# New call lists for every engine, decay rows kept once with one scan for each running sum, and a buffer of its own for the Newton product

## The edit

`D` keeps the decays of each weight set once (514 columns and a pad), `starts` is half as long, and `forward` and `backward` get an index k: one scan of 514 elements for each sum, where one of 1028 took both. So 16 scans become 32; the counts of `fs_ok` and `ys_ok` double (in `times_v`, `wkv_exp`, `make_D`, `make_turn`, `recip` too). The scan of the exponentials (k = 0) waits for `wkv_min` only. `tn` is a tensor of its own, and `forward` no longer waits for `rn_ok`. `HOME` gives other banks.

All five call lists are written anew. SP: the loads in another order (below); stores 1, 0, 3, 2, then 4 to 7. ACT: 25 table loads, 9 of them behind `features(3)` where there were 10, and behind `gate_h(3)` 4 where there were 5. PE: `gate_in(0, 1)` and `scores(0)` earlier, `weight_sums` behind `conv_turns(0, 1)`, `scores(2)` and two `log_decays` of batch 2 ahead of `ffn_up(1, 1)`, and more waits between the calls (on `vv_ok`, `zs_ok`, `dex_ok`, `wmean_ok`, `ty_ok`, `r2_ok`, `x2_ok`, `yzT_ok`, `U_ok`, `q2T_ok`). On POOL `first_turn` stands ahead of `own_times_v(0)`, `times_v(1)` ahead of `own_times_v(1)`. The lists of DVE for batches 0 to 2 and a part of the next are shown.

```diff
@@ -90,7 +89,7 @@
         ones = sb("ones", [P, P])
         tri = sb("tri", [P, P])
         late = sb("late", [P, P])
-        starts = sb("starts", [P, CT, T], BF16)
+        starts = sb("starts", [P, T], BF16)
         cols = sb("cols", [P, NR])
         condc = sb("condc", [TE, B])
         ctanh = sb("ctanh", [P, B])
...
@@ -125,12 +124,12 @@
         xb2 = xn[:].rearrange("p b a c -> p (b a) c")
         E = sb("E", [P, 2, 2, CT, TS])
         own = sb("own", [P, 2, 2, 2, CT * T])
-        D = sb("D", [P, 2, L + 1])
-        Fs = sb("Fs", [P, 2, L])
-        Ys = sb("Ys", [P, 2, L])
+        D = sb("D", [P, 2, CT * TS + 1])
+        Fs = sb("Fs", [P, 2, 2, CT * TS])
+        Ys = sb("Ys", [P, 2, 2, CT * TS])
         nd = sb("nd", [P, 2, 2, CT * T])
-        rd = Ys[:, 0, 0:2 * CT * T].rearrange("p (w t) -> p w t", w=2)
-        tn = Fs[:, 0, 0:2 * CT * T].rearrange("p (w t) -> p w t", w=2)
+        rd = Ys[:, 0, :, 0:CT * T]
+        tn = sb("tn", [P, 2, CT * T])
         rn = rd
         th = sb("th", [P, CT * T])
         uT = sb("uT", [P, 2, CT, T])
...
@@ -249,7 +248,7 @@
             return 0 if b == 0 else b + 1
 
         def d_rows(w):
-            return D[:, w, 0:L].rearrange("p (k c t) -> p k c t", k=2, c=CT)
+            return D[:, w, 0:CT * TS].rearrange("p (c t) -> p c t", c=CT)
 
         def own_e(b):
             return own[:, b % 2, :, 0, :]
...
@@ -307,28 +306,28 @@
 
             load_k(0)
             load_k(1)
+            load_b1()
+            load_inw()
+            load_x(3)
+            load_x(2)
+            load_b2()
+            load_x(0)
+            load_w2()
+            load_w1()
+            load_outw()
+            load_xT(0)
             load_x(1)
-            load_outw()
-            load_x(3)
-            load_xT(0)
+            load_xT(2)
+            load_k(2)
+            load_xT(3)
+            load_xT(1)
+            load_lnb()
             load_k(3)
-            load_inw()
-            load_w2()
-            load_k(2)
-            load_w1()
-            load_b2()
-            load_xT(3)
-            load_xT(2)
-            load_lnb()
-            load_x(0)
-            load_b1()
-            load_xT(1)
-            load_x(2)
             load_lng()
+            store(1)
             store(0)
-            store(1)
+            store(3)
             store(2)
-            store(3)
             store(4)
             store(5)
             store(6)
...
@@ -347,7 +346,7 @@
             def make_starts():
                 pool.memset(starts[:], 1.0).then_inc(starts_ok, 1)
                 pool.wait_ge(starts_ok, 1)
-                pool.memset(starts[:, :, 0:1], 0.0).then_inc(starts_ok, 1)
+                pool.memset(starts[:, 0:1], 0.0).then_inc(starts_ok, 1)
 
             def make_tri():
                 pool.memset(tri[:], 1.0).then_inc(tri_ok, 1)
...
@@ -372,8 +371,7 @@
             def first_turn():
                 pool.wait_ge(turn_ok, 2)
                 for w in range(2):
-                    last = pool.tensor_scalar(d_rows(w)[:, :, :, T], turn_d[:, w, :, 0].unsqueeze(1).broadcast_to(
-                        [P, 2, CT]), 1.0, None, ALU.mult)
+                    last = pool.tensor_scalar(d_rows(w)[:, :, T], turn_d[:, w, :, 0], 1.0, None, ALU.mult)
                 last.then_inc(Dt_ok, 1)
 
             def scale_outw():
...
@@ -498,91 +496,91 @@
                 pool.tensor_scalar(Q2[:, i % 2], Y[:, i % 2], qq[:, i:i + 1], ROUND, ALU.mult, ALU.add)\
                     .then_inc(Q2_ok, 1)
 
+            make_tri()
+            make_ident()
+            times_v(0)
             make_starts()
-            make_tri()
-            times_v(0)
             turn_decay()
+            first_turn()
             own_times_v(0)
-            first_turn()
-            make_ident()
+            times_v(1)
+            make_late()
             own_times_v(1)
-            make_late()
-            times_v(1)
             second_ratio(0)
             log_decays(0, 0)
+            log_decays(0, 1)
+            times_v(2)
+            state_values(0)
+            second_ratio(1)
+            skip_term(0, 0)
+            own_times_v(2)
+            skip_term(0, 1)
+            add_skip(0)
+            log_decays(1, 0)
             scale_outw()
-            times_v(2)
-            log_decays(0, 1)
-            state_values(0)
-            skip_term(0, 0)
-            skip_term(0, 1)
-            second_ratio(1)
-            add_skip(0)
             norm_y(0, 0)
-            own_times_v(2)
             norm_y(0, 1)
-            log_decays(1, 0)
+            log_decays(1, 1)
             times_v(3)
-            log_decays(1, 1)
+            residual_bias(0)
             norm_h(0)
...
@@ -651,19 +649,18 @@
             def make_D(b):
                 act.wait_ge(starts_ok, 2)
                 act.wait_ge(dec_ok, 1)
-                act.wait_ge(ys_ok, 2 * b)
+                act.wait_ge(ys_ok, 4 * b)
                 for w in range(2):
                     for ct in range(CT):
-                        last = act.activation(d_rows(w)[:, :, ct, 0:T], starts[:], ACT.Copy,
+                        last = act.activation(d_rows(w)[:, ct, 0:T], starts[:], ACT.Copy,
                                               scale=decay[:, w, ct, b:b + 1])
                 last.then_inc(D_ok, 1)
 
             def make_turn(b):
                 act.wait_ge(turn_ok, 2)
-                act.wait_ge(ys_ok, 2 * b)
+                act.wait_ge(ys_ok, 4 * b)
                 for w in range(2):
-                    last = act.activation(d_rows(w)[:, :, :, T], turn_d[:, w, :, b].unsqueeze(1).broadcast_to(
-                        [P, 2, CT]), ACT.Copy)
+                    last = act.activation(d_rows(w)[:, :, T], turn_d[:, w, :, b], ACT.Copy)
                 last.then_inc(Dt_ok, 1)
 
             def recip_seed(b, w0, w1):
...
@@ -1032,7 +1026,7 @@
 
             def make_pads():
                 dve.memset(mhalf[:], -0.5).then_inc(mhalf_ok, 1)
-                dve.memset(D[:, :, L:], 0.0)
+                dve.memset(D[:, :, CT * TS:], 0.0)
                 dve.memset(E[:, :, :, :, T:], 0.0).then_inc(pads_ok, 1)
 
             def decay_factor():
...
@@ -1067,7 +1061,7 @@
                 dve.wait_ge(dec_ok, 1)
                 for w in range(2):
                     for ct in range(CT):
-                        last = dve.tensor_scalar(d_rows(w)[:, :, ct, 0:T], starts[:], decay[:, w, ct, 0:1], None,
+                        last = dve.tensor_scalar(d_rows(w)[:, ct, 0:T], starts[:], decay[:, w, ct, 0:1], None,
                                                  ALU.mult)
                 last.then_inc(D_ok, 1)
 
...
@@ -1091,32 +1085,34 @@
                 dve.wait_ge(own_ok, b + 1)
                 dve.tensor_scalar(own_e(b), own_e(b), EXP_MAX, None, ALU.min).then_inc(omin_ok, 1)
 
-            def forward(b, w):
-                dve.wait_ge(ev_ok, b + 1)
+            def forward(b, w, k):
+                if k == 0:
+                    dve.wait_ge(emin_ok, b + 1)
+                else:
+                    dve.wait_ge(ev_ok, b + 1)
                 dve.wait_ge(D_ok, b + 1)
                 dve.wait_ge(Dt_ok, b + 1)
                 dve.wait_ge(pads_ok, 1)
-                if b >= 1:
-                    dve.wait_ge(rn_ok, seeds(b))
-                dve.tensor_tensor_scan(Fs[:, w], D[:, w, 0:L], E[:, b % 2].rearrange("p k c t -> p (k c t)"), 0.0,
-                                       ALU.mult, ALU.add).then_inc(fs_ok, 1)
-
-            def backward(b, w):
-                dve.wait_ge(fs_ok, 2 * b + w + 1)
+                dve.tensor_tensor_scan(Fs[:, w, k], D[:, w, 0:CT * TS],
+                                       E[:, b % 2, k].rearrange("p c t -> p (c t)"), 0.0, ALU.mult,
+                                       ALU.add).then_inc(fs_ok, 1)
+
+            def backward(b, w, k):
+                dve.wait_ge(fs_ok, 4 * b + 2 * w + k + 1)
                 if b >= 1:
                     dve.wait_ge(rat_ok, b)
                     dve.wait_ge(rat2_ok, b)
-                dve.tensor_tensor_scan(Ys[:, w][:, ::-1], D[:, w, 1:L + 1][:, ::-1], Fs[:, w][:, ::-1], 0.0,
-                                       ALU.mult, ALU.add).then_inc(ys_ok, 1)
+                dve.tensor_tensor_scan(Ys[:, w, k][:, ::-1], D[:, w, 1:CT * TS + 1][:, ::-1], Fs[:, w, k][:, ::-1],
+                                       0.0, ALU.mult, ALU.add).then_inc(ys_ok, 1)
 
             def add_own(b, w):
-                dve.wait_ge(ys_ok, 2 * b + w + 1)
+                dve.wait_ge(ys_ok, 4 * b + 2 * w + 2)
                 dve.wait_ge(ownv_ok, b + 1)
                 if b >= 1 and w == 1:
                     dve.wait_ge(r2_ps, b)
                 for ct in range(CT):
                     s = slice(ct * T, (ct + 1) * T)
-                    y = Ys[:, w].rearrange("p (k c t) -> p k c t", k=2, c=CT)[:, :, ct, 0:T]
+                    y = Ys[:, w].rearrange("p k (c t) -> p k c t", c=CT)[:, :, ct, 0:T]
```

(123 more changed lines are left out.)

479 lines of the change are left out of this document (241 added, 238 removed).

## The computation

```python
def bi_wkv(r, k, v, w, u, time_emb):          # k = v here
    tf = sigmoid(sum(time_emb, -1))[:, None, None]
    decay = exp(-exp(w)) * (0.5 + 0.5 * tf[:, :, 0])
    ek = exp(minimum(k, 30.0)); ekv = ek * v
    # forward and backward over t: a = a * decay + ekv_t ; b = b * decay + ek_t
    euk = exp(minimum(u + k, 30.0))
    num = nf + nb - ekv + euk * v
    den = df + db - ek + euk
    return sigmoid(r) * (num / maximum(den, 1e-08)) * (0.8 + 0.2 * tf)

x = x + attn(bi_wkv(x, side, side, w1, u1, cond))     # Mamba-2-like block
x = x + ffn(bi_wkv(x, side, side, w2, u2, cond))      # ternary weights
```

## Baseline

| | |
|---|---|
| three runs | 225.58 us median (223.62 to 227.23) |
| profiled execution | 226.96 us; its span, first to last instruction, 225.0 us |
| busy: PE, DVE, ACT, POOL | 150.2 (67%), 190.0 (84%), 173.5 (77%), 149.4 us (66%) |
| instructions of these | 692, 287, 297, 172 |
| granted clock of PE, mean | 0.894 of full speed |
| load of one batch of k, 256 KB, issue to landing | 4.4 us (median) |

### One profiled run, no edit

The page is one execution under the profiler, slowest core; times in us unless marked ns, Lnnn a source line. Parts: engine busy times, 40 slices in busy tenths (PEclk is TensorE's granted clock), DMA queues, the critical chain, the costliest instruction groups (busy, mean ns, idle before and its releaser), DMA issues.

```text
span 225.0 us, 2670 instructions
## 1 busy us (share of the span) xinstructions
PE 150.2 (67%) x692; PEld 104.0 (46%) x692; DVE 190.0 (84%) x287; ACT 173.5 (77%) x297; POOL 149.4 (66%) x172
## 2 busy tenths in 40 slices
PE   0000009926998878689886999999999913911693
PEld 0000007706476564366654548687466802511562
DVE  1759998999998999948999998989976695798871
ACT  4506496799992756769987898899799999997751
POOL 3799302094449990396981948867959897879662
PEclk9999999975799988799999599999999995695589
DMA  6993370000020000000000000000000000000012
GB/s 199 361 423 143 82 245 0 3 0 0 6 90 0 0 0 0 0 4 0 1 1 0 0 0 3 0 3 1 0 0 1 3 0 0 1 23 25 34 36 70
DMA packets 5439, 9.89 MB, mean 44 GB/s; under 512 B 817, under 2 KB 3505, under 8 KB 5169
## 3 DMA queue, kind: packets, MB, share of 16 engines
q1 hardware_dynamic: 5056, 9.71, 12.2%
q10 hardware_dynamic: 368, 0.03, 0.1%
HBM read 8.69 MB, written 1.05 MB: 43 GB/s over the span
## 4 chain that ended last, share of the span: by engine, by line
POOL 15%; PE 13%; issue 10%; DVE 6%; ACT 6%; DVEq 0%; POOLq 0%; ACTq 0%
PE banks L1533 12%; POOL qr L441 2%; POOL wn L498 2%; DVE own L1303 2%; PE banks L1530 2%; POOL grs L441 1%; POOL h L467 1%; ACT junk_q L818 1%; POOL gq L490 1%; DVE Fs L1101 1%; POOL qfl L491 1%; POOL dec L411 1%; ACT w2T L630 1%; POOL qmv L439 1%; POOL stdf L486 1%
## 5 line engine op out<-in xcount | busy, mean ns | idle before, releaser
L411 POOL TENSOR_TENSOR dec<-tri,la 128x1024 f32<-128x1024 f32 x8 | 16.9, 2112 | 15.5 <-DVE la L1179 14.5
L1533 PE MATMUL banks<-inw,uT 128*128 128x8 f32 (+1 forms) x64 | 21.7, 465 | 4.5 <-DVE uT L1147 3.9
L1101 DVE TENSOR_TENSOR_SCAN Fs<-D,E 128x1028 f32<-128x1028 f32 x8 | 18.4, 2320 | 4.6 <-POOL D L375 3.8
L1109 DVE TENSOR_TENSOR_SCAN Ys<-D,Fs 128x1028 f32<-128x1028 f32 x8 | 22.2, 2806 | 0.0
L1533 PE MATMUL banks<-dec,late 128*128 128x512 f32 x32 | 20.0, 754 | 1.8 <-POOL dec L411 1.8
L1533 PE MATMUL banks<-uT,inw 128*128 128x256 f32 x80 | 20.6, 402 | 0.0
L1190 DVE SCALAR_TENSOR_TENSOR cv<-banks,cols,cv 128x255 f32<-128x255 f32 (+2 forms) x48 | 19.2, 473 | 0.1
L1120 DVE SCALAR_TENSOR_TENSOR nd<-Ys,gap,own 128x512 f32<-128x512 f32 x16 | 18.5, 1205 | 0.0
L1533 PE MATMUL banks<-outw,yzT 128*128 128x256 f32 x64 | 16.6, 416 | 2.1 <-ACT yzT L771 2.1
L1533 PE MATMUL banks<-wabs,ones 128*128 128x2 f32 x2 | 0.6, 347 | 25.3 <-ACT dec L618 25.3
L1533 PEld LDWEIGHTS banks<-uT,inw 128*128 128x128 f32 x80 | 15.6, 202 | 3.9 <-issue 2.0
(11 more groups left out here) (176 smaller groups left out, 484.6 us busy)
## 6 DMA issues: line engine op xcount, KB each, us to landing
wn<-in_w_dram SPq DMA_DIRECT2D x2, 1024.0 KB, 11.3
inw<-in_in_w_dram SPq DMA_DIRECT2D x1, 1160.0 KB, 8.5
vT<-in_kT_dram SPq DMA_DIRECT2D x4, 256.0 KB, 4.4
xn<-in_x_dram SPq DMA_DIRECT2D x4, 256.0 KB, 5.2
...
```

The costliest lines, as they stand in the source:

```text
L411: pool.tensor_tensor(dec[:, c], tri[:].unsqueeze(1).broadcast_to([P, NH, P]), la[:, b % 2, c, :].unsqueeze(2).broadcast_to([P, NH, P]), AL ...
L1101: dve.tensor_tensor_scan(Fs[:, w], D[:, w, 0:L], E[:, b % 2].rearrange("p k c t -> p (k c t)"), 0.0, ALU.mult, ALU.add).then_inc(fs_ok, 1)
L1109: dve.tensor_tensor_scan(Ys[:, w][:, ::-1], D[:, w, 1:L + 1][:, ::-1], Fs[:, w][:, ::-1], 0.0, ALU.mult, ALU.add).then_inc(ys_ok, 1)
L1533: return pe.matmul(dst, lhsT, rhs, start=start, stop=stop)
```

## On the chip

Change in run time: -4.3%.

The changed kernel takes 215.03 us (median of 4 runs, 213.74 to 216.22) against 226.41 for the kernel before in the same runs (223.62 to 227.8): a ratio of 0.957, 95% interval 0.944 to 0.971. The profiled execution took 213.74 us (span 212.0), 13.2 less than the one before; it is the fastest of the four.

The account below looks back on a forecast made before the run. DVE sets the pace to about 125 us, PE is full to 179, then no engine is. Terms +1.6 - 0.6 - 1.5 - 4.4 - 1.3 = -6.2 us give 220.8 profiled, 219.4 median; range 212 to 228.

Parts of the forecast that it names:

- rival (a): DVE loses 4 us to GpSimd's holding of SBUF instead of 9.9, so 213.5 us; chance 0.15.
- A scan for each sum: DVE's 16 scans of 1028 become 32 of 514, at 0.1 us more each: +1.6 us.
- `first_D`: Head: decay rows kept once halve what it writes, -0.6 us; ScalarE's shorter make_D gives nothing to the end by itself.
- The Newton product's own buffer: forward(b) no longer waits for the previous recip, but that wait was already met: 0.
- The head: GpSimd's first_turn ahead of own_times_v(0): writes 2.3 us sooner, first scan held 2.34 us, 2.1 us loss moves to recip: 0.
- The turns: DVE and GpSimd alternate by whole instructions on SBUF operands; new lists pair them better: -1.5 us (bounds -7.4 to +3).
- Idle time of DVE: Work placed ahead of softplus_in(2) fills a 3.6 us wait, shorter make_D removes 0.8 us: -4.4 us.
- The tail's table load: Behind gate_h(3), where ScalarE is on the path, one table load of 1283 ns fewer: -1.3 us.
- (b): PE starts its full stretch no earlier, so savings ahead of it are spent waiting: 223.3 us; chance 0.22.
- (c): Instructions fall off their places, DVE-GpSimd conflicts move to other pairs, half of the 4.4 us idle returns: 224.6 us; chance 0.12.
- (d): Slower: each of 16 new scan boundaries admits a GpSimd instruction, DVE loses 13.9 us more: 233.3 us; chance 0.09.
- Loads, PE's waits: Reordered loads on SP's queue still land in time; added semaphore waits hold only PE's own next calls: 0 each.

Follow-up runs that it names:

- The lists' run: Old functions (whole scans, decay rows twice, Newton product in the scans' buffer) under the changed kernel's call lists and PSUM places: 214.19 us, ratio 0.938 to the kernel before.
- the second and third profiles: Profiles of two further runs of the unchanged changed kernel, on other experiments' chips: 214.87 us (ratio 0.939) and 215.34 us (0.952).
- the moved call: Changed kernel with softplus_in(2) put back ahead of clip_weights(1) to own_min(3) in VectorE's list alone: 218.75 us, ratio 0.972 to the kernel before.
- The pairing's run: Changed kernel with softplus_out(0) put back ahead of features(0) and add_own(1,1), so log_decays runs beside add_own: 218.10 us, ratio 0.970 to the kernel before.

## Review

### Why the prediction was right

It was right in direction and range, and its terms moved the way that they were forecast; the forecast 219.4 us was 4.4 too high, outside the 216.5 to 221.5 that went with it and nearer to rival (a)'s 213.5. On the profiled executions it said 220.8 and 213.74 came, 7.1 less. Of these, 3.1 stand in the turns behind the head, 1.6 in the tail and 0.8 in the idle time, all three forecast too low; the rest isn't accounted for, and the execution is the fastest of four. What was put back piece by piece (a pairing 2.7, the idle time 1.4, a load 1.4 to 1.7) is half of the gain of 11.4 us; the rest is seen in the profiles and was not tried. By its steps:

- *A scan for each sum, +1.6.* Two halves of 1201 ns against 2284 are 0.12 us more, 16 of them +1.9. Right. The estimate of 0.06 us each by the Trainium skill ("VectorE: DVE Perf Modes", the section on the TRN2 errata) is half of that.
- *`first_D`, -0.6; ScalarE's `make_D` towards 497 ns.* 1.1 us instead of 1.7, and 498 ns. Right.
- *The Newton product's own buffer, 0.* The lists' run does without it and is as fast as the changed kernel, so it is worth nothing under these lists together with the cut scans; by itself it wasn't tried.
- *The head, 0.* `gated(0)` ends 0.25 us later, the loss of 2.1 us went to `recip` as forecast, and putting `own_times_v(0)` back changes nothing. The first scan begins at 12.13 us instead of 14.01, 0.9 us ahead of the 13 that I had set as a sign of being wrong; its pair then pays it back, as priced.
- *The turns, -1.5.* This is the term that was mis-sized most. In the groups above DVE is held for 8.9 us (forward scans 5.2, backward 0.2, `add_own` 1.4, `recip` 2.1) instead of 11.7, which is -2.8 in all. But 4.8 of the 8.9 stand in the head (the first pair of scans 1.9, `recip` 2.1, the second `add_own` 0.8), where 3.0 stood before; behind the head, which this term is about, the turns fell by 4.6. I had counted these pairings too low: the first `log_decays` alone, put at -1.8, is 2.7 by the run that puts it back.
- *Idle time of DVE, -4.4.* Between `gated(0)` and `gated(3)` DVE idles for 2.5 us (101.36 less 98.84 busy) instead of 7.7:

```profile
33.83:145.50 111.67, 94.59 (x399) 63.98 (x400) 103.94 (x139) 88.00 (x153) 70.03 (x59) 0.89 0.02 6
```

```profile
34.08:135.44 101.36, 87.93 (x395) 59.65 (x396) 98.84 (x153) 82.67 (x145) 62.90 (x58) 0.95 0.02 6
```

  Near in sum (in the second and third profiles, with their waits for PE, it idles for 4.8 and 4.5 us). By cause it was half right: the moved call alone is worth 1.4 to 2.0 us of the 3.6, and the rest goes with the other lists.
- *The tail's table load, -1.3.* Right: one load put back behind `gate_h(3)` costs 1.4 to 1.7 us. (ScalarE's list names the tables six times behind `gate_h(3)` before and five times after, not five and four; the difference is the forecast one, and the load of `ffn_silu(4)` was not dropped but moved ahead of it.) I had also read all 3.7 us of waits for `qfl` as the tail's; 0.9 of them stand at 169.66 us, ahead of it. But the tail fell by more. From `gated(3)` to the end of the span it was 79.5 us and is 76.6 (75.9 and 76.2 in the second and third profiles). DVE's and ScalarE's busy time moved over the last `residual`. The two stages before, then after:

```profile
145.50:178.90 33.40, 32.36 (x172) 23.67 (x171) 26.98 (x53) 31.82 (x59) 25.98 (x38) 1.00 0.01 1
178.90:225.00 46.10, 22.10 (x122) 15.36 (x120) 34.30 (x63) 35.65 (x57) 33.41 (x57) 0.74 0.07 23
```

```profile
135.40:170.70 35.30, 34.09 (x179) 24.55 (x178) 31.21 (x60) 34.29 (x63) 26.29 (x42) 1.00 0.00 1
170.70:212.00 41.30, 20.09 (x120) 14.24 (x118) 30.73 (x56) 33.02 (x53) 27.55 (x53) 0.78 0.08 26
```

  The new lists do 4.2 us more of DVE's work and 2.5 more of ScalarE's while PE is full, and that stage is 1.9 us longer, and GpSimd's busy time in the tail falls from 33.41 to 27.55 us. I had read the tail's lists for loads only. That the lists do this is seen; how the 1.6 us beyond the load divide among them wasn't tried.
- *Rival (a), more of the turns go.* Its time was the nearest, its condition didn't come: DVE was to lose 4 us to turns in place of 9.9, and loses 8.9. The time came down by the tail and the idle time as well. *(b), PE keeps the gain.* Ruled out for this change: the last `residual` is 8.2 us sooner (5.8 and 6.2 in the other two profiles), and what the pairing and the idle time cost ahead of that stretch arrives behind it in full. *(c)* fell: the instructions pair as laid in the runs that put a piece back. *(d)* fell: forward scans are held for 5.2 us, but for 2.6 also in the lists' run, whose eight scans are whole (mean 2607 ns against 2284), so the new boundaries cost some 2.6 us and not 13.9; `add_own` and the backward scans are held for 9.8 us less.
- *Loads, PE's waits, 0.* Nothing in the waits after points to either; they weren't tried alone, and of the five lists only GpSimd's was put back whole.

The prediction cited a rule (the Trainium skill, "SBUF — State Buffer", the section on who interferes with whom: the first to issue keeps the pair for the whole instruction). The pairing's run agrees with it: 4.09 us instead of 1.42.
